# Expert and state products with high and low weight parts side by side, and a re-ordered token stage

### What is the reference?

```python
B, T, D, INNER, N, V, L, P = (4, 1024, 256, 512, 64, 50257, 4, 5000)   # token layers; T is 512 here
DECAY, INP = (0.95, 0.05)
x = tok_emb[tokens] + pos_emb[jnp.arange(tokens.shape[1])][None]
# each of 4 token layers:
    xp = x @ W_in_l.T
    x_in, x_gate = jnp.split(xp, 2, axis=-1)
    ... (causal depthwise convolution of 4 taps over x_in, plus cb, gives xc)
    u = _silu(jnp.transpose(xc, (0, 2, 1)))
    Bu = u @ WB.T
    # scan over the 512 positions: h = DECAY * h + INP * bu
    y = hs @ WC.T + Dv * u
    y = y * _silu(x_gate)
    y = y @ Wo.T
    z = y + x
    ... (layer norm of z with g and b)
# then the blocks, each on the normalised sum so far
h = _L0_tok_ref(...)
h = h + _L0_attn_ref(_layernorm(h), ...)    # selective scan, 16 states
h = h + _L0_ffn_ref(_layernorm(h), ...)     # slot attention with 16 experts
h = h + _L1_attn_ref(_layernorm(h), ...)    # gated grouped convolution, two projections
h = h + _L1_ffn_ref(_layernorm(h), ...)     # 8 experts, top 2 of 2048 rows, hidden width 704:
    h = _silu(jnp.einsum('td,ehd->teh', xt, W1)) * jnp.einsum('td,ehd->teh', xt, W3)
    out = jnp.einsum('teh,edh->ted', h, W2)
    y = jnp.einsum('te,ted->td', cw, out)
```

### What was edited?

In the token stage W_B and u are now split as well: W_B's high and low halves stand side by side as one 128-column stationary tile, u is split into a high part (a second SiLU on ScalarE) and a low part (a subtraction on GpSimd), and the product runs as 8 float32r matmuls; the scan runs over 128 rows, and the state's output product contracts over 128 rows with W_C held twice. The first of the four projections is issued ahead of the output projection, W_in is split in two halves, and the orders on VectorE and GpSimd follow. In the last stage the down projection multiplies the high part of the hidden rows with high and low weights in one product of 512 columns; the low part takes the high weights alone (256 columns). The last chunk of 64 hidden units is held twice, high in the upper and low in the lower partitions, and has one matmul. The two halves of the output are scaled on ScalarE and added on VectorE. In between, the fourth stage's input weights arrive and are split in halves, and 34 and 14 matmuls whose result is not used are issued at the end of the third and at the start of the fourth stage. The diff, cut to its core (declarations, semaphore lists, loads and smaller re-orderings are left out):

```diff
@@ -197,19 +201,37 @@
                     output_of_state(n - 2, s, (2, 3))
                 if mid:
 
-                    at(pe, u_ready, MI * n)
+                    at(pe, u_low, MI * n - 1)
                     at(pe, hs_ready, n - 1)
                     if s == 1:
-                        pe.wait_ge(w_b_loaded, l * 16 + 16)
+                        at(pe, w_b_split, l * 2 + 2)
+                    for k in range(MI - 1):
+                        pe.matmul(bank[PB][:, :], w_b_parts[:, k, :], u_parts[:, 0, k, :], start=(k == 0), stop=False)
                     for k in range(MI):
-                        mm = pe.matmul(bank[PB][0:N, :], w_b[:, k, :], u[:, (s + 1) % 2, k, :], start=(k == 0), stop=(k == MI - 1))
-                    mm.then_inc(bu_psum, 1)
+                        if k == MI - 1:
+                            at(pe, u_low, MI * n)
+                        pe.matmul(bank[PB][0:N, :], w_b_parts[:, k, 0:N], u_parts[:, 1, k, :], start=False, stop=False)
+                    pe.matmul(bank[PB][:, :], w_b_parts[:, MI - 1, :], u_parts[:, 0, MI - 1, :], start=False, stop=True).then_inc(bu_psum, 1)
+
+                def project(m):
+                    at(pe, p_conv, n * MI + m - 1)
+                    for k in range(KD):
+                        mm = split_product(pe, bank[PP[m % 2]][:, :], w_parts(k, m * P), x_parts(s, k), k == 0, k == KD - 1)
+                    mm.then_inc(p_psum, 1)
+                    at(pe, g_ready, n * MI + m)
+                    for k in range(KD):
+                        mm = split_product(pe, bank[PG][:, :], w_parts(k, INNER + m * P), x_parts(s, k), k == 0, k == KD - 1)
+                    mm.then_inc(g_psum, 1)
+
+                if new:
+                    at(pe, xT_ready, n + 1)
+                    if s == 0:
+                        at(pe, w_in_low_set, l * 2 + 1)
+                    project(0)
                 if old:
 
                     at(pe, yg_ready, MI * (n - 1))
-                    if new:
-                        at(pe, xT_ready, n + 1)
-                    else:
+                    if not new:
                         at(pe, z_ready, 2 * n - 4)
                     if s == 2:
                         pe.wait_ge(w_out_loaded, l * 16 + 16)
...
@@ -220,18 +242,10 @@
                                                start=(k == 0), stop=(k == MI - 1))
                         mm.then_inc(o_psum, 1)
                 if new:
-                    at(pe, xT_ready, n + 1)
-                    if s == 0:
-                        at(pe, w_in_split, l * 2 + 2)
-                    for m in range(MI):
-                        at(pe, p_conv, n * MI + m - 1)
-                        for k in range(KD):
-                            mm = split_product(pe, bank[PP[m % 2]][:, :], w_parts(k, m * P), x_parts(s, k), k == 0, k == KD - 1)
-                        mm.then_inc(p_psum, 1)
-                        at(pe, g_ready, n * MI + m)
-                        for k in range(KD):
-                            mm = split_product(pe, bank[PG][:, :], w_parts(k, INNER + m * P), x_parts(s, k), k == 0, k == KD - 1)
-                        mm.then_inc(g_psum, 1)
+                    for m in range(1, MI):
+                        if s == 0 and m == 2:
+                            at(pe, w_in_low_set, l * 2 + 2)
+                        project(m)
                 if mid:
                     at(pe, hs_ready, n)
                     if s == 1:
...
@@ -281,9 +295,18 @@
 
                         at(act, yt_ready, n * MI - MI)
                     act.activation(u[:, s % 2, m, :], acc[:, m % 2, :], ACT.Silu).then_inc(u_ready, 1)
+                    if m == 0:
+
+                        at(act, bu_psum, n)
+                    act.activation(u_parts[:, 0, m, :], acc[:, m % 2, :], ACT.Silu).then_inc(u_high, 1)
 
                 if mid:
                     state_high()
+                if s == 0:
+
+                    act.wait_ge(w_b_loaded, l * 16 + 16)
+                    at(act, bu_psum, n)
+                    act.activation(w_b_parts[:, :, 0:N], w_b[:, :, :], ACT.Copy).then_inc(w_b_split, 1)
                 at(act, e_loaded[s % 2], (l * 2 + s // 2) * 16 + 16)
                 if not isinstance(n, int) or n >= 2:
                     at(act, e_high_stored[s % 2], (l * 2 + s // 2) * 16)
...
@@ -353,7 +382,7 @@
 
                     at(dve, bu_psum, n)
                     at(dve, hs_ready, n - 1)
-                    dve.tensor_tensor_scan(hs[:, :], decay[:, :], bank[PB][0:N, :], 0.0, ALU.mult, ALU.add).then_inc(hs_made, 1)
+                    dve.tensor_tensor_scan(hs[:, :], decay[:, :], bank[PB][:, :], 0.0, ALU.mult, ALU.add).then_inc(hs_made, 1)
                 if last:
 
                     if s == 3:
...
@@ -446,20 +484,38 @@
                     at(pool, g_ready, n * MI + m + 1)
                     pool.tensor_tensor(yg[:, s % 2, m, :], yt[:, m % 2, :], sg[:, s % 2, m, :], ALU.mult).then_inc(yg_ready, 1)
 
+            def low_u(n, s, ms):
+
+                for m in ms:
+                    at(pool, u_high, n * MI + m + 1)
+                    at(pool, u_ready, n * MI + m + 1)
+                    at(pool, bu_psum, n)
+                    pool.tensor_tensor(u_parts[:, 1, m, :], u[:, s % 2, m, :], u_parts[:, 0, m, :], ALU.subtract).then_inc(u_low, 1)
+
             def step(l, s, n, new, mid, old, last):
                 if old:
                     gate(n - 2, s, (2, 3))
+                if mid:
+                    if last:
+                        at(pool, x_ready, n - 2)
+                    at(pool, e_high, n)
+                    pool.tensor_tensor(split[:, (s + 1) % 2, :].bitcast(F32R), split[:, (s + 1) % 2, :], high[:, (s + 1) % 2, :], ALU.subtract).then_inc(e_low, 1)
+                if old:
                     at(pool, var, n - 1)
                     at(pool, rstd_ready, n - 2)
                     pool.tensor_tensor(ve[:, s % 2, :], mv[:, s % 2, :, 1], K["eps"][:, 0:TT], ALU.add).then_inc(veps, 1)
                     at(pool, veps, n - 1)
                     at(pool, x_ready, n - 3)
                     pool.tensor_tensor(rstd[:, s % 2, :], ve[:, s % 2, :], K["mhalf"][:, 0:TT], ALU.pow).then_inc(rstd_ready, 1)
+                if new:
+                    low_u(n, s, (0, 1, 2))
                 if mid:
-                    at(pool, e_high, n)
-                    pool.tensor_tensor(split[:, (s + 1) % 2, :].bitcast(F32R), split[:, (s + 1) % 2, :], high[:, (s + 1) % 2, :], ALU.subtract).then_inc(e_low, 1)
                     at(pool, o_psum, 2 * n - 4)
-                    gate(n - 1, s + 1, (0, 1))
+                    gate(n - 1, s + 1, (0,))
+                if new:
+                    low_u(n, s, (3,))
+                if mid:
+                    gate(n - 1, s + 1, (1,))
 
             pipeline(pool, step)
 
...
@@ -1442,6 +1498,10 @@
             for b in range(B):
                 if b + 1 < B:
                     cross_score(b + 1)
+                if b == B - 1:
+                    pe.wait_ge(cd_ready, 2 * B - 2)
+                    for _ in range(34):
+                        pe.matmul(bank[0][:, 0:P], ident[:, :], ident[:, :], start=True, stop=True)
                 turn_cross(b)
                 cross_output(b)
                 if b + 1 < B:
...
@@ -1961,8 +2023,9 @@
 
         @block.tensor
         def _(pe):
+            for _ in range(14):
+                pe.matmul(bank[7][:, 0:P], ident[:, :], ident[:, :], start=True, stop=True)
             nm.pe_turn(pe, 0)
-            pe.wait_ge(w_split, 1)
             in_parts = lambda k, o: (w_in2[:, 0, k, o:o + P], w_in2[:, 1, k, o:o + P])
             x_parts = lambda k: (xT2[:, 0, k, :], xT2[:, 1, k, :])
 
...
@@ -2050,8 +2115,12 @@
 
         @block.scalar
         def _(act):
-            act.wait_ge(in_loaded, 16)
-            act.activation(w_in2[:, 0, :, :], w_in[:, :, :], ACT.Copy).then_inc(w_high, 1)
+            def high_in(i):
+                act.wait_ge(in_loaded[i], 16)
+                act.activation(half_of(w_in2[:, 0, :, :], i), half_of(w_in[:, :, :], i), ACT.Copy).then_inc(w_high, 1)
+
+            act.preload_act_table(ACT.Silu)
+            high_in(0)
 
             def turned(b):
                 at(act, nm.xT_psum, b + 1)
...
@@ -2317,8 +2395,12 @@
                 need(pe, y_ready, i)
                 if i == 0:
                     pe.wait_ge(table_ready, 3)
-                for c, (c0, n) in enumerate(FC):
-                    mm = split_product(pe, bank[6][:, 0:D], (hT[0:n, 0, c, :], hT[0:n, 1, c, :]), w_parts(i, slice(0, n), W13 + c * D, W13 + (c + 1) * D), c == 0, c == len(FC) - 1)
+                for c in range(len(FC)):
+                    both = w[:, bass.ds(slot[i], 1), :, W13 + c * D:W13 + (c + 1) * D].rearrange("p o j c -> p (o j) c")
+                    mm = pe.matmul(bank[6][:, :].rearrange("p (j c) -> p j c", j=2), hT[:, 0, c, :], both, start=(c == 0), stop=(c == LAST))
+                    if c < LAST:
```

(79 more changed lines are left out.)

80 lines of the change are left out of this document (45 added, 35 removed).

### What did one profiled run look like?

One profiled execution on the slowest core, in us unless ns is written; L12 is line 12 of the kernel. 1 busy time (PEld: TensorE's weight loads), 2 busy tenths in 40 slices (PEclk: granted clock), 3 DMA queues, 4 the chain that ended last, 5 costly groups with the idle time before them and its releaser, 6 DMA issues. The chain is left out here.

```text
span 1853.8 us, 25820 instructions
## 1 busy us (share of the span) xinstructions
PE 1592.6 (86%) x8430; PEld 1212.9 (65%) x8430; DVE 1168.2 (63%) x2126; ACT 815.8 (44%) x1359; POOL 695.0 (37%) x574
## 2 busy tenths in 40 slices
PE   5999999997788687698788898785999887999997
PEld 3777677675566575577666653264777666888886
DVE  4788788876688998998999540054445443333343
ACT  4444444441479869669875121112222221232231
POOL 6344343444155755665776200000002223324332
PEclk9999999998988899898999998887999998999998
DMA  5433433341100000000000719903911038464221
GB/s 182 170 125 132 173 132 151 129 152 52 37 1 1 2 1 1 2 1 1 2 1 2 289 50 422 386 0 114 300 57 35 32 139 328 134 225 140 35 38 24
DMA packets 58937, 194.43 MB, mean 105 GB/s; under 512 B 9488, under 2 KB 36496, under 8 KB 41648
## 3 DMA queue, kind: packets, MB, share of 16 engines
q1 hardware_dynamic: 49024, 176.30, 25.7%
q0 software_dynamic: 9792, 16.60, 4.3%
HBM read 127.69 MB, written 65.18 MB: 104 GB/s over the span
## 5 line engine op out<-in xcount | busy, mean ns | idle before, releaser
L987 DVE TENSOR_TENSOR_SCAN s_hs<-s_dA,bank 128x512 f32<-128x512 f32 x256 | 302.1, 1207 | 17.6 <-PE bank L677 6.8
L666 PE MATMUL bank<-ident,s_w 128*128 128x128 f32 x1024 | 173.6, 297 | 50.3 <-DVE s_hs L987 36.4
L677 PE MATMUL bank<-ident,s_hs 128*128 128x128 f32 x1024 | 172.4, 296 | 45.3 <-DVE s_hs L987 27.6
L1117 POOL TENSOR_TENSOR s_w<-s_dtxT,s_bc 128x512 f32<-128x512 f32 x128 | 133.0, 1040 | 155.0 <-PE bank L666 151.5
L677 PEld LDWEIGHTS bank<-ident,s_hs 128*128 128x128 f32 x1024 | 131.4, 153 | 78.0 <-DVE s_hs L987 42.3
L825 ACT ACTIVATE s_dA<-s_dt,s_neg_a 128x512 f32<-128x512 f32 x256 | 172.9, 712 | 8.6 <-DVE s_hs L987 8.6
L666 PEld LDWEIGHTS bank<-ident,s_w 128*128 128x128 f32 x1024 | 128.4, 153 | 73.0 <-DVE s_hs L987 43.6
L39 PE MATMUL bank<-s_w,s_xT 128*128 x702 | 171.5, 389 | 2.6 <-DVE s_hh L2424 1.3
L39 PE MATMUL bank<-xT,w_in_high 128*128 128x512 f32 x512 | 165.8, 399 | 2.9 <-DVE xT L343 2.0
L1126 POOL TENSOR_TENSOR s_y<-s_y,s_part 128x512 f32<-128x512 f32 x118 | 151.8, 1287 | 30.1 <-ACT s_part L837 29.7
L408 DVE SCALAR_TENSOR_TENSOR acc<-bank,taps,acc 128x511 f32<-128x511 f32 (+2 forms) x192 | 143.2, 746 | 26.6 <-ACT acc L297 22.0
(11 more groups left out here) (364 smaller groups left out, 3027.0 us busy)
## 6 DMA issues: line engine op xcount, KB each, us to landing
s_w<-expert_parts SPq DMA_DIRECT2D x16, 2176.0 KB, 11.7
s_W<-in_s_W SPq DMA_DIRECT2D x32, 1024.0 KB, 16.1
expert_rows<-s_pad SPq DMA_DIRECT2D x8, 2193.0 KB, 23.0
expert_low<-in_s_w SPq DMA_DIRECT2D x16, 1088.0 KB, 5.0
expert_parts<-expert_high SPq DMA_DIRECT2D x16, 1088.0 KB, 4.0
expert_parts<-expert_low SPq DMA_DIRECT2D x16, 1088.0 KB, 4.0
s_Wg<-in_s_Wg SPq DMA_DIRECT2D x16, 1024.0 KB, 18.4
w_in<-in_W_inT SPq DMA_DIRECT2D x4, 1024.0 KB, 7.4
```

The source lines that it names most:

```text
L666: mm = pe.transpose(input_bank(g, c)[:, t * P:(t + 1) * P], w[:, g % 2, t, c * P:(c + 1) * P], ident[:, :])
L677: mm = pe.transpose(state_bank(g, t)[:, c * P:(c + 1) * P], hs[:, g % 2, c, t * P:(t + 1) * P], ident[:, :])
L987: dve.tensor_tensor_scan(hs[:, g % 2, c, :], dA[:, (g * MI + c) % AHEAD, :], input_bank(g, c)[:, :], 0.0, ALU.mult, ALU.add).then_inc(hs_r ...
L1117: pool.tensor_tensor(w[:, g % 2, t, :], dtxT[:, b % 2, t, :], bc[:, b % 2, t, g % S:g % S + 1].broadcast_to([P, INNER]), ALU.mult).then_in ...
```

### How fast was the old version?

| what | value |
|---|---|
| time before, median of 3 runs | 1848.66 us (1848.58 to 1858.19) |
| the profiled execution: its own time | 1855.56 us |
| the profiled execution: span | 1853.8 us |
| TensorE matmul busy | 1592.6 us, 86% |
| TensorE weight load busy | 1212.9 us, 65% |
| VectorE busy | 1168.2 us, 63% |
| ScalarE busy | 815.8 us, 44% |
| GpSimd busy | 695.0 us, 37% |
| mean granted TensorE clock | 0.937 of full speed |

### What was predicted before the run?

The prediction took TensorE to bound the token and expert stages. From 1848.7 us it took 23 (token stage), 16 (expert stage) and 4 (start of the fourth stage), giving 1806 us, range 1788 to 1827 us.

### Faster or slower?

New time over old: 0.9755, so faster.

The changed kernel takes 1807.91 us (median of 4 runs, 1803.2 to 1811.11), the kernel before 1849.47 us (median of 4, 1848.58 to 1858.19). The ratio is 0.9755, 95% interval 0.9724 to 0.9787: faster by 41.6 us of medians. The two profiled executions lie 46.4 us apart (spans 1853.8 and 1807.4), a little more than the medians.

The account below looks back on a forecast made before the run.

Parts of the forecast that it names:

- The state input product gets 1.7 us a step cheaper: Token stage: eight float32r matmuls, about 1.9 us, replace the float32 product of u and W_B, 3.65 us a step.
- That gives 27 us over 16 steps, 23 with a discount for VectorE: Token stage: 1.7 us a step makes 27 us over 16 steps, counted as 23 us in all.
- discount for VectorE: Token stage: 27 us cut to 23, as VectorE is already busy 20 us of a step that shrinks to 22.8.
- GpSimd has room, 11 of 24.5 us in use: Token stage: four added subtractions, 5.6 us a step, go on GpSimd, which has 11 of 24.5 us in use.
- The expert stage gains 0.4 us a tile, 16 us: Expert stage: down matmuls fall from 2.57 to 2.15 us, 0.4 less a tile, 16 us over 39 tiles.
- 0.24 + 0.143: Expert stage, down product: 0.24 us put for a matmul of 512 columns, 0.143 for one of 256.
- The added copies: Expert stage: added copies on ScalarE and VectorE stay off the path, both engines being busy under 40%.
- The start of the fourth stage gives 4 us: Start of fourth stage: halved weights and filler matmuls may give 4 us; TensorE busy 58 of 80 us, clock 0.83.
- The way to slower: Token stage: GpSimd's subtractions stretch VectorE's work, step 26 us instead of 24.5, costing 24 us, total 1853; slower by over 0.5%: 0.03.

### Why was the prediction right, and where it was not?

**The main cause.** The kernel got faster because TensorE, busy 96.6 of 100 us in the token stage and 284 of 290 in the expert stage, was given less to do in both, and both gains are local. In the token stage the cheaper state input product is worth 12.3 us of the 19.8 gained; the other 7.5 came with the new order and the halved weights, which no run takes apart. In the expert stage the down product takes 2.06 us a tile in place of 2.51. With the token stage's part of the change alone the kernel took 1830.4 us against 1854.3 (ratio 0.9876), with the expert stage's part alone 1830.4 against 1854.3 (0.9894); the product of the two, 0.9771, is nearly the whole 0.9755. The forecast of 1806 us met 1807.91. Stage by stage the sum was close too: 23 us put for the token stage and 19.8 gained, 16 for the expert stage and 17.1, 4 for the start of the fourth and 3.9. Part of that is luck: inside the token stage the cheaper product gave only about half of the 23 us, a gain from the order that had no number of its own made up for most of the rest, and 1.5 of the 3.9 us did not come back in other kernels with the same fourth stage.

**The state input product gets 1.7 us a step cheaper: right.** A float32 product of 3.65 us was to become eight float32r matmuls of 0.24, 1.9 us. It takes 1.83, 0.23 a matmul.

**That gives 27 us over 16 steps, 23 with a discount for VectorE: this step failed, and the total hid it.** The token stage gained 19.8 us, and only in part for the reason given. With the product issued twice (3.68 us again, all else as changed) the token stage was 12.3 us longer; so the shorter product is worth 12.3 us, and the rest of the change 7.5. A plain step went from 26.15 to 24.8 us. It had been read as 24.5 before the change, from a window of 98 us that held the product four times but only about 3.6 steps, one of them the first of a layer with 30.3 us. The steps that start a layer (28.6 to 30.3 us before, 27.0 after) had not been looked at: the doubled product did not lengthen them at all.

**GpSimd has room, 11 of 24.5 us in use: this failed, and it is where most of the missing part went.** Idle time was taken for slack. From the end of a step's convolutions to its output projection, GpSimd now runs six operations of about 1.27 us back to back, two of them new. The chain is a ring: last projection, convolution, gates on GpSimd, output projection, the next three projections. With the new subtractions cut to 64 of 512 columns and TensorE's work untouched, the plain step fell from 24.8 to 24.2 us, the layer's first from 27.0 to 26.05, and the token stage got 10.9 us shorter. That is about what the subtractions cost. VectorE, on which the discount was put, had the same 21.3 us of work in that run and did not hold the step at 24.8. TensorE waits for its gate input all the same, 0.65 us a step. Moving ScalarE's high part of u later cut that wait to 0.28 us and changed nothing (1810.53 us, the token stage ending at the same 461.2): the time came back as waits for GpSimd's results. No run took both waits away, so what the 0.65 us would then be worth stays open.

**A further loss that was not foreseen: 4.8 us at the start.** In the second step VectorE's copy of 128x4 numbers took 4.52 us, as GpSimd's 4.88 us subtraction on the experts' weights ran at the same time and ended at the same moment. The scan, ScalarE and TensorE stood behind it, TensorE for 4.90 us. In the kernel before the copy came 0.25 us after GpSimd's subtraction had ended and took 0.16 us; the new subtractions on GpSimd push the long one into it. With the copy moved one step up, that step fell from 25.2 to 20.1 us, and the token stage got 4.8 us shorter. By "SBUF — State Buffer", section "Who interferes with whom", in the Trainium skill, a VectorE instruction in a two-port mode, which a copy can enter, contends with GpSimd, and whichever of the two issues first keeps the shared ports for its whole instruction while the other is blocked; a VectorE instruction with two SBUF inputs contends with a GpSimd instruction that reads SBUF; one with at most one SBUF input outside those modes does not. That the 128x4 copy ran in such a mode no run here shows, but its 4.52 us fit it. On the other two the trace agrees: in the run with the early copy the scan, which reads one operand from PSUM, took its usual 1.22 us in the middle of GpSimd's 4.90, and the two-input subtraction right after it took 2.70 in place of 0.69.

**The expert stage gains 0.4 us a tile, 16 us: right, and a little small.** With the expert stage's part alone, tiles follow each other at the same 6.70 us. A tile went from 7.25 to 6.70 us, 0.55 less: 0.45 in the down product (2.51 to 2.06 us) and about 0.1 in the up product behind it (1.49 to 1.40). A matmul of 512 columns and one of 256 together take 0.35 us, where 0.24 + 0.143 had been put. Over 38 tiles 19.5 us were gained. 1.9 us went back before the first tile, where TensorE waits for rows and weights from DRAM (0.6 to 2.9 us in the other kernels with this change), and 0.5 in the tail, so the stage gained 17.1. The added copies stayed off the path, as argued: TensorE was busy 252.5 of 253 us in the tiles.

**The start of the fourth stage gives 4 us: about right, with luck in it.** That stage took 99.2 us before and 95.3 after, but 96.7 to 96.9 in four other kernels with the change in it, a gain of 2.4; in two kernels without it, 99.2 and 98.9. TensorE's wait before its first projection there fell from 5.55 us to 3.38 (3.4 to 3.6 in the four). The rest goes with the granted clock, whose mean over the stage was 0.94 before, 0.98 after and 0.96 in the four. The filler of 34 matmuls at the end of the third stage works both ways in the trace. The rows for the last transposes were ready at 1239.43 us, and TensorE, still in its unused matmuls, transposed them from 1242.18 on; but its granted clock then was 1.00, which is 2.4 GHz (before, it ran at the 1.2 GHz level and the clock over 1264 to 1274 us was 0.59), so that eight transposes took 1.04 us (before: 1.97) and the product after them 3.72 (before: 6.46). From the rows being ready to the last addition to h it is 9.0 us after and 9.9 before. The slot stage as a whole varied from 219 to 223 us among the runs, with and without the filler, so what the filler is worth by itself stays open.

**The way to slower: wrong in its number, right in one engine.** It had GpSimd and VectorE setting a step of 26 us against 24.5. GpSimd's subtractions do hold the step back, by 0.6 us, but at 24.8, below the 26.15 it had been.

### What carries over to other kernels?

Where TensorE is busy nearly all of a stage (97 and 98% here), fewer matmul microseconds shorten it, but only until the next ring of waits; find that ring by following one item from engine to engine through a step, since an engine that is idle for a third of the time (GpSimd, busy 16.3 of 24.8 us) can still have no slack between the two points where others wait for it. Measure the step from a landmark to the same landmark, and first steps of a layer by themselves. When one kernel moves work to GpSimd, look at what VectorE does at the same time, small copies and two-input operations above all. And to split a gain between a cheaper operation and a new order, give the new kernel the old cost back by issuing the operation twice.

### What did the runs show of the hardware that was not expected?

- A VectorE copy of 128x4 float32 took 4.52 us beside a GpSimd subtraction of 128x2176, against 0.28 to 0.30 us elsewhere in the changed kernel and 0.16 at this place in the kernel before. A subtraction of 128x512 with both inputs in SBUF took 5.16 us at 68.10 us, beside another of GpSimd's (4.80 us from 67.91), against 0.69.
- An operand's second half of 256 columns costs less than a second matmul: 18 matmuls of 256 columns took 2.51 us (0.14 each), six of 512 and five of 256 took 2.06, though the columns streamed only fell from 18 x 256 = 4608 to 6 x 512 + 5 x 256 = 4352. So about 0.1 us of the 0.45 can come from fewer columns (4608 - 4352 = 256, at the 0.45 ns a column of a 512-column matmul in 0.23 us), and the rest goes with seven matmuls and weight loads fewer; no run takes these two apart.
- The same matmul ran in 0.23 us at the full clock and 0.43 after a pause. The stall of 4.90 us at 44 us was followed by a stretch from 49.31 us in which matmuls started every 0.43 us, at the 1.2 GHz level, before they went back to 0.23 (granted clock 0.53 from 49.3 to 54.4 us and 1.00 after that). With the copy moved, TensorE's wait was 3.97 us shorter and the step 5.04: the stall cost TensorE more than its own length.
